# Moving copies, norms and transposes between engines' queues in a fused attention and feed-forward kernel

### Which function is being tuned?

```python
def attn(x):                       # 16 heads of 64
    q, k, v = x @ Wq, x @ Wk, x @ Wv          # per head
    qf, kf = elu(q) + 1, elu(k) + 1
    kv, z = sum_s(kf^T v), sum_s(kf)
    ctx = (qf @ kv) / (qf . z + 1e-6)
    return ctx @ Wo
x = x + layernorm(attn(layernorm(x)))
x = x + layernorm(tanh(layernorm(x) @ weight @ aux_weight1 @ aux_weight2 + bias))
```

### What was edited?

The copy of the transposed feed-forward input from PSUM to SBUF (`xn2t`) moves from ScalarE to VectorE for sequence 0. In the slots with a tile of x, GpSimd runs the norm of x (`norm1`) ahead of the small operations of the other norms, and TensorE runs its transposes (`t1`) between the two halves of the attention instead of after it. The attention denominators of the last two groups go to the other half of PS_H, and the wait for their copy moves to the second half of the feed-forward. At the end, the second last tile's copy goes first on ScalarE, and the last tile's transposes come after the feed-forward matmuls of the second last.

```diff
     def ps_den(b):
-        return PS_A[0:16, 512:1024] if b == 0 else PS_H[0:16, 0:512]
+        if b == 0:
+            return PS_A[0:16, 512:1024]
+        return PS_H[0:16, 512:1024] if b >= 6 else PS_H[0:16, 0:512]
...
+        def turned2(g):
+            return (v_t2, g + 1) if g < NT else (a_t2, g + 1 - NT)
...
+                if T >= B0 and k_tile(T + 1) is not None:
+                    norm1(k_tile(T + 1))
+                if k_tile(T - 1) is not None:
+                    for g in b_tiles(T)[:1]:
+                        rstd2(g)
                 if b_tile(T - 3) is not None:
                     rstd4(s - 3)
-                for g in b_tiles(T)[:1]:
-                    rstd2(g)
+                if k_tile(T - 1) is None:
+                    for g in b_tiles(T)[:1]:
+                        rstd2(g)
                 if b_tile(T - 3) is not None and s - 3 < NG - 1:
                     shift4(s - 3)
-                if T >= B0 and k_tile(T + 1) is not None:
-                    norm1(k_tile(T + 1))
...
-            def attend(g):
+            def attend(g, u):
...
                 for h in range(2):
+                    if h and u is not None:
+                        t1(u)
                     for c in range(NCH):
...
             def ffn_half(g, h, b, u):
                 if h == 0:
-                    e.wait_ge(a_t2, g + 1)
+                    e.wait_ge(*turned2(g))
...
-                    if b is not None:
+                    if b is not None and b < 6:
                         e.wait_ge(a_den, b + 1)
...
                 elif g + 1 < NT:
-                    e.wait_ge(a_t2, g + 2)
+                    e.wait_ge(v_t2, g + 2)
+                elif b is not None and b >= 6:
+                    e.wait_ge(a_den, b + 1)
...
-                if T >= B0 and k_tile(T) is not None:
-                    t1(k_tile(T))
...
-                if b_tile(T - 1) is not None and s - 1 >= NT:
+                if b_tile(T - 1) is not None and NT <= s - 1 < NG - 1:
                     t2(s - 1)
                 if b_tile(T - 2) is not None:
                     ffn_half(s - 2, 1, b, k_tile(T))
+                if s - 1 == NG - 1:
+                    t2(s - 1)
...
+            def xn2t(g):
+                e.wait_ge(p_t2, g + 1)
+                if g >= 2:
+                    e.wait_ge(p_h, g - 1)
+                e.tensor_copy(xn2t_b[g % 2][:], ps_turn2(g)).then_inc(v_t2, 1)
...
+                if b_tile(T - 1) is not None and s - 1 < NT:
+                    xn2t(s - 1)
                 for g in b_tiles(T)[:1]:
                     resid(g)
...
-                for g in b_tiles(T - 1)[1:]:
-                    square3(g)
+                if s - 1 == NG - 2:
+                    xn2t(s - 1)
...
                 if b_tile(T - 3) is not None and k_tile(T - 1) is None:
                     square4(s - 3)
+                for g in b_tiles(T - 1)[1:]:
+                    square3(g)
                 for g in b_tiles(T)[:1]:
                     square2(g)
+                if den_at(T) is not None and T >= B0:
+                    den_out(den_at(T))
                 if b_tile(T - 3) is not None and k_tile(T - 1) is not None:
                     square4(s - 3)
-                if den_at(T) is not None and T >= B0:
-                    den_out(den_at(T))
-                if b_tile(T - 1) is not None and s - 1 < NT:
-                    xn2t(s - 1)
...
-                if b_tile(T - 1) is not None and s - 1 >= NT:
+                if b_tile(T - 1) is not None and s - 1 >= NT and s - 1 != NG - 2:
                     xn2t(s - 1)
```

More of the change, by code:

```diff
@@ L231, in build_nc @@
         v_kv = sem("dve_kv_half")
+        v_t2 = sem("dve_xn2t")
         a_t2 = sem("act_xn2t")
@@ L532, in t1 @@
                     elif g == B0 + 6:
-                        e.wait_ge(a_t2, s - 1)
+                        e.wait_ge(v_t2, s - 1)
                 for c in range(NCH):
@@ L671, in attend @@
                 if g > NT + 1:
-                    e.wait_ge(a_t2, g - 1)
+                    e.wait_ge(a_t2, g - 1 - NT)
                 for h in range(2):
+                    if h and u is not None:
+                        t1(u)
                     for c in range(NCH):
@@ L712, in _ @@
                 for g in b_tiles(T)[:1]:
-                    attend(g)
+                    attend(g, k_tile(T))
                 if b is not None and T >= B0:
@@ L741, in _ @@
                     ffn_half(s - 2, 1, b, k_tile(T))
+                if s - 1 == NG - 1:
+                    t2(s - 1)
                 for g in b_tiles(T)[1:]:
-                    attend(g)
+                    attend(g, None)
                 if kvs[2] is not None:
@@ L977, in xn2t @@
                     e.wait_ge(p_h, g - 1)
+                if g == NT:
+                    e.wait_ge(v_t2, NT)
                 e.activation(xn2t_b[g % 2][:], ps_turn2(g), AF.Copy).then_inc(a_t2, 1)
```

### Where does the old version spend its time?

One profiled execution on the slowest core, in us unless ns is written; L12 is line 12 of the kernel. 1 busy time (PEld: TensorE's weight loads), 2 busy tenths in 40 slices (PEclk: granted clock), 3 DMA queues, 4 the chain that ended last, 5 costly groups with the idle time before them and its releaser, 6 DMA issues.

```text
span 510.9 us, 10179 instructions; the slowest of 8 cores (507.0 to 511.2 us)
## 1 busy us (share of the span) xinstructions
PE 407.4 (80%) x2960; PEld 208.6 (41%) x3008; DVE 273.6 (54%) x327; ACT 363.9 (71%) x510; POOL 300.8 (59%) x489
## 2 busy tenths in 40 slices
PE   0444598988788859896887889998998998999962
PEld 0334455545444434442443444443443443444431
DVE  3354478988689453456643373564463545252323
ACT  1657667996788356687657878896887886766753
POOL 4666756873333355447766566466567575667653
PEclk9999999999999989999798999999999999999977
DMA  7999995551521346325322623453362643633203
GB/s 184 261 249 263 238 263 196 175 185 67 156 89 44 123 99 194 116 95 149 142 82 86 165 86 103 110 164 124 115 198 108 175 157 125 188 147 126 83 34 130
DMA packets 29877, 73.98 MB, mean 145 GB/s; under 512 B 4480, under 2 KB 12800, under 8 KB 29824
## 3 DMA queue, kind: packets, MB, share of 16 engines
q1 hardware_dynamic: 22848, 51.85, 32.0%
q10 hardware_dynamic: 4608, 16.78, 9.9%
q0 software_dynamic: 2368, 4.72, 6.3%
HBM read 60.88 MB, written 16.91 MB: 152 GB/s over the span
## 4 chain that ended last, share of the span: by engine, by line
PE 33%; issue 20%; ACT 14%; POOL 13%; DVE 9%; DMA 8%; ACTq 1%; POOLq 1%; DVEq 0%; SPq 0%
PE PS_H L508 14%; PE PS_A L508 8%; DMA first<-x 5%; POOL r_s L400 5%; PE PS_G L508 4%; DVE big_aq L841 4%; PE PS_K L508 3%; POOL ve_s L398 3%; DMA xb_b<-wt 3%; ACT exq_b L971 2%; DVE kf_b L780 2%; ACT junk_b L1027 2%; POOL big_aq L471 2%; ACT junk_b L1036 1%; POOL mb_s L466 1%
## 5 line engine op out<-in xcount | busy, mean ns | idle before, releaser
L508 PE MATMUL PS_H<-big_wt,xn2t_b 128*128 128x512 bf16 x425 | 106.3, 396 | 16.1 <-ACT xn2t_b L978 8.1
L400 POOL TENSOR_TENSOR r_s<-ve_s,pw_s 128x1 f32<-128x1 f32 x128 | 80.9, 632 | 19.6 <-POOL ve_s L398 0.9
L841 DVE SCALAR_TENSOR_TENSOR big_aq<-PS_A,r_s,xb_b 128x1024 f32<-128x1024 f32 x24 | 30.8, 1284 | 95.9 <-POOL r_s L400 95.9
L398 POOL TENSOR_SCALAR ve_s<-ss_s 128x1 f32<-128x1 f32 x96 | 26.1, 272 | 90.8 <-ACT junk_b L1036 44.7
L508 PEld LDWEIGHTS PS_H<-big_wt,xn2t_b 128*128 128x128 bf16 x432 | 42.0, 101 | 67.2 <-issue 28.2
L508 PE MATMUL PS_A<-big_a,qf_b 128*128 128x512 bf16 x244 | 58.4, 392 | 7.1 <-DVE big_aq L841 6.6
L1036 ACT ACTIVATE junk_b<-big_aq,nm_s 128x1024 bf16<-128x1024 f32 x32 | 36.8, 1151 | 33.4 <-DVE big_aq L841 33.3
L780 DVE SCALAR_TENSOR_TENSOR kf_b<-ex_b,kf_b 128x1024 bf16<-128x1024 bf16 x32 | 45.1, 1410 | 19.8 <-ACT ex_b L961 19.4
L788 DVE SCALAR_TENSOR_TENSOR qf_b<-exq_b,qf_b 128x1024 bf16<-128x1024 bf16 x32 | 44.4, 1387 | 10.5 <-ACT exq_b L971 10.4
L848 DVE SCALAR_TENSOR_TENSOR big_aq<-big_aq,r_s 128x1024 f32<-128x1024 f32 x31 | 39.6, 1278 | 17.9 <-POOL big_aq L442 17.9
L471 POOL TENSOR_SCALAR big_aq<-big_aq,r_s,mb_s 128x1024 bf16<-128x1024 f32 x32 | 42.2, 1320 | 7.8 <-POOL mb_s L466 7.1
(11 more groups left out here) (112 smaller groups left out, 775.9 us busy)
## 6 DMA issues: line engine op xcount, KB each, us to landing
first<-x ACTq DMA_DIRECT2D x32, 512.0 KB, 5.7
xb_b<-x SPq DMA_DIRECT2D x32, 512.0 KB, 3.6
y<-big_aq SPq DMA_DIRECT2D x31, 512.0 KB, 3.0
rdbc_b<-rden_scratch SPq DMA_DIRECT2D x16, 512.0 KB, 7.1
xb_b<-wt SPq DMA_DIRECT2D x8, 512.0 KB, 13.0
xb_b<-wo SPq DMA_DIRECT2D x8, 512.0 KB, 8.0
big_a<-a POOLq DMA_DIRECT2D x1, 2048.0 KB, 41.4
big_aq<-a POOLq DMA_DIRECT2D x1, 2048.0 KB, 74.1
```

The source lines that it names most:

```text
L398: small(e.tensor_scalar(ve, var, scale, float(EPS_LN), ALU.mult, ALU.add))
L400: return e.tensor_tensor(dst, ve, pw_s[:], ALU.pow)
L508: return e.matmul(out, lhsT, rhs, start=start, stop=stop, skip_group_check=True)
L841: e.scalar_tensor_tensor(x1_b[g % 5], ps_att(g)[:], r2_s[g % 2][:], xb_b[xb_index(g) % 3][:], ALU.mult, ALU.add).then_inc(v_x1, 1)
```

### What were the times without the change?

| | |
|---|---|
| median of 3 runs | 513.39 us (513.37 to 513.61) |
| the profiled execution | 513.45 us |
| its span on the core shown | 510.9 us (cores 507.0 to 511.2) |
| TensorE matmul busy | 407.4 us (80%) |
| ScalarE busy | 363.9 us (71%) |
| GpSimd busy | 300.8 us (59%) |
| VectorE busy | 273.6 us (54%) |
| chain that ended last, by engine | PE 33%, issue 20%, ACT 14%, POOL 13%, DVE 9%, DMA 8% |

### What was predicted before the run?

The prediction took the chain freeing sequence 0's single attention buffer to set the slot. Gains of 8 us net there and 3 us in the tail, less 1 for slow matmuls, gave 503 us, range 495 to 510.

### Faster or slower?

The kernel now needs 3.6% less time.

The changed kernel takes 495.34 us (median of 4 runs, 494.22 to 495.75), where the kernel before took 513.50 us on the same chip: a ratio of 0.9638 (95% interval 0.9618 to 0.9659), about 18.6 us less. The forecast was 503 us with a range of 495 to 510; 0.9638 of the 513.39 us known at the time is 494.8 us. Executions in which the cores of one die ran longer at a lower granted clock are left out of every median and ratio in this document.

A forecast was written before the change was run, and what follows sets the result against it.

The forecast's parts named there:

- The attention's single buffer: Sequence 0: attention of tile g+1 waits for tile g's square sum, inverse deviation and residual add; that chain sets the slot.
- the square on ScalarE that stood behind the copy of the transposed x: Eight slots with x: the square starts 1.57 us late behind ScalarE's copy; the change takes that off each slot.
- the feed-forward norm that stood behind the norm of x: GpSimd: the feed-forward norm could start at 248.90 but waits until 251.54, 2.64 us on the feed-forward's branch.
- the norm of x would come to stand in front of a ready inverse deviation: GpSimd, eight slots: a cost within the 3 us; worst case eight times 2.64, 21 us, less gains, about 517 us.
- the 3 us that the forecast took off: Sequence 0: deduction for slots where the norm of x precedes a ready inverse deviation, and for VectorE's new copies.
- 1.4 us a slot, 11 us: Gain counted over the eight slots with a tile of x, the two branches (1.57 and 2.64 us) overlapping.
- 8 us net for sequence 0: Gain of 11 us in the eight slots with x, less 3 us; the other slots were given nothing.
- the sixteen copies taken from ScalarE: Other slots of sequence 0: ScalarE, relieved of the copies, was not alone the limit there; counted as nothing.
- the last sixteen matmuls start 3 us earlier: Tail: with the copy ahead, the last sixteen matmuls can start near 495.5 instead of 498.73, counted as 3 us.
- 1 us for slow matmuls: Deduction from the total 11 us gain for matmuls that may still run slowly.
- The forecast of 10 us: Whole kernel: 11 us together from sequence 0 (8) and tail (3), less 1 for slow matmuls.
- the 2 us counted for the tail: Tail: 3 us for the earlier last sixteen matmuls, less 1 us for matmuls that may still run slowly.

The follow-up runs named there:

- all four kernels with a part undone: Changed kernel with one part put back: transposes of x 501.8 us; GpSimd's order 502.01 us; sixteen copies on ScalarE 500.31 us; tail and last two denominators 496.09 us.

### Why the prediction had the side right and the size too small

**The main cause.** The kernel became 18 us faster because, in the eight slots of sequence 0 that carry a tile of x, the attention and what follows it no longer stand so long in line behind the work on x; 14.0 us of the 17.7 us of the two traces lie there. It is two queues in two places. In the first four of these slots (0 to 3) it is TensorE's: with the transposes of x moved into the attention, and nothing else, these four slots went from 44.73 to 37.69 us and the kernel took 0.9845 of its time, 8.0 us less. In the other four (6 to 9) it is GpSimd's: with its old order put back into the changed kernel these four went from 46.99 to 56.29 us, and the attention stood 9.3 us, halfway through, for the normalised x. The early norm alone gained 2.1 us in all (4.63 in slots 6 to 9, with 2.40 lost in slots 4 and 5), and the moved transposes alone nothing in slots 6 to 9; there the move needs the early norm.

**What was right.** The attention's single buffer, the square on ScalarE that stood behind the copy of the transposed x, and the feed-forward norm that stood behind the norm of x were named, and the runs show each. That the norm of x would come to stand in front of a ready inverse deviation was named as well: in slot 7 it does so for 2.81 us, and with GpSimd's order put back slots 0 to 3 got 1.7 us shorter and slots 4 and 5 0.9, together near the 3 us that the forecast took off.

**The step that failed: one slot's numbers for all eight.** The forecast read slot 7 (the square of the attention 1.57 us late on one branch, the feed-forward norm 2.64 us on the other), took 1.4 us a slot, 11 us, and took off 3 us: 8 us net for sequence 0. Measured, sequence 0 gave 14.4 us: 14.0 in the eight slots and 2.0 in slots 10 to 15, less 1.6 in slots 4 and 5. Slot 7 itself gained 0.23 us. The gain is in slots that look different: slots 0 and 8, which also hold denominators, got 2.66 and 4.28 us shorter, slot 6 2.76. Slot 0 before, in the timeline (the denominators are PS_H<-qf_b,zblk_b):

```profile
169.49 3.61 PE L508 MATMUL PS_A<-big_a,qf_b 128*128 128x512 bf16 x16
173.03 1.89 PE L508 MATMUL PS_H<-qf_b,zblk_b 128*16 128x512 bf16 x8
174.86 0.62 PE L535 MATMUL PS_H<-eye_b,first 128*128 128x128 bf16 x8
175.69 1.02 ACT L943 ACTIVATE xnt<-PS_H 128x1024 bf16<-128x1024 bf16 x1 [4.81 <-PE PS_H L535]
176.60 1.02 ACT L1027 ACTIVATE junk_b<-PS_A 128x1024 bf16<-128x1024 f32 x1
```

and in the changed kernel:

```profile
171.19 0.61 PE L546 MATMUL PS_H<-eye_b,first 128*128 128x128 bf16 x8
171.63 1.89 PE L519 MATMUL PS_A<-big_a,qf_b 128*128 128x512 bf16 x8
172.00 1.02 ACT L968 ACTIVATE xnt<-PS_H 128x1024 bf16<-128x1024 bf16 x1 [1.40 <-PE PS_H L546]
173.45 1.89 PE L519 MATMUL PS_H<-qf_b,zblk_b 128*16 128x512 bf16 x8
173.67 1.02 ACT L1054 ACTIVATE junk_b<-PS_A 128x1024 bf16<-128x1024 f32 x1 [0.65 <-PE PS_A L519]
```

Before, the transposes stood behind the attention and behind 1.89 us of denominators, so that the square came 3.50 us after the attention's end (173.10 to 176.60), not 1.57 as in slot 7. After, it comes 0.15 us behind it (173.52 to 173.67), while the denominators still run. The slot went from 10.81 to 8.15 us.

**A term that was missing: the clock.** The forecast counted waits in these slots and no change of pace. But in the eight slots the same matmuls kept TensorE busy 78.1 us before and 73.7 after, at a mean granted clock of 0.92 and 0.91 of 2.4 GHz before (slots 0 to 3 and 6 to 9) and 0.96 in both after: up to 4.4 of the 14.0 us. What such a difference is worth shows between the cores of one execution, with GpSimd's old order put back: slots 6 to 9 took 53.8 to 54.0 us on the three cores whose TensorE was busy 40.5 to 40.6 us there, and 56.0 to 57.2 on the five where it was busy 43.6 to 45.2. Nothing was tried with the clock held, so how much of the gain is the clock's alone stays open.

**A term set to nothing: the copies.** The forecast gave nothing for the sixteen copies taken from ScalarE, because ScalarE alone was not the limit. With the copies back on ScalarE the changed kernel took 0.9749 of the time before instead of 0.9638, 5.7 us; in the slots of the traced core it is 3.6 us, 2.0 of them in slots 0 to 3 and 1.4 in slots 10 to 15, which carry no x (3.0 there on most cores). An engine busy 71% of the time can still be the one that is waited for where its operations stand in a queue of fixed order.

**The tail: the matmuls came earlier, the end did not.** The forecast let the copy go ahead that TensorE waited for, so that the last sixteen matmuls start 3 us earlier, and took off 1 us for slow matmuls. They do start earlier: 14.95 us after the start of the last attention, where it was 18.90. But with the order of the tail and the last denominators' place put back together the kernel took 496.09 us, 0.7 us more and within the intervals. The denominators account for 1.17 us of slots 16 to 30; from the last attention to the end it takes as long in either order (29.93 and 29.98 us). What failed here is the path: the forecast took TensorE for what ends last. On six of the eight cores of the changed kernel the last matmul ends 18.6 us after the start of the last attention, on the other two 21.4, where the sixteen ran at a lower clock; the end comes after 30.0 to 30.3 us on all. The last tile's `tanh` on core 5, and then on core 7 (timeline):

```profile
473.76 3.61 PE L519 MATMUL PS_K<-big_wt,xn2t_b 128*128 128x512 bf16 x16 [1.43 <-ACT xn2t_b L1005]
478.27 1.28 DVE L871 SCALAR_TENSOR_TENSOR big_aq<-big_aq,r_s 128x1024 f32<-128x1024 f32 x1 [2.42 <-POOL big_aq L449]
479.65 1.02 ACT L1037 ACTIVATE big_aq<-PS_K 128x1024 f32<-128x1024 f32 x1 [1.15 <-DVE big_aq L871]
...
485.07 1.02 ACT L1037 ACTIVATE big_aq<-PS_K 128x1024 f32<-128x1024 f32 x1 [1.86 <-PE PS_K L519]
```

On core 5 the sixteen matmuls end at 477.37, and the `tanh` waits 2.28 us longer, for the last norm of an earlier tile (VectorE's L871, which waited for GpSimd's L449). From 473.3 us on the chain that ended last on core 5 goes through those last norms, handed from GpSimd to VectorE to ScalarE, and through no matmul; on core 7 the slow matmuls end a chain just as long. The 1.39 us that the traced core gained there is luck of the clock: of the kernel before five cores, with TensorE busy 18.0 to 18.1 us in it, took 31.3 to 31.5 us from the last attention to the end, and three, with 16.6 us for the same matmuls, 29.9 to 30.1.

**Luck in the sum.** The forecast of 10 us is 8 too small. Sequence 0 is short by 6.4 us, and sequence 1, with 1.6 us mostly from the last denominators' place, was left out; the 2 us counted for the tail do not come from its new order, so that an error the other way hides a part of the rest.

**Left open.** The early place of the denominators' copy on ScalarE, ahead of the last norm's square, was kept in all four kernels with a part undone and was not tried by itself. TensorE's feed-forward waited for this copy 5.3 us in the kernel before, 2.30 of it in slot 8 and 0.67 in slot 4, and not at all in the changed one; how much of the 4.28 us of slot 8 belongs to it is not shown. Time differences come from the slowest core of several runs and slot sums from one traced core; they agree to 1 or 2 us, not better.

### What carries over to other kernels?

Where every engine takes its work in a fixed order, look in each kind of slot for what stands in line in front of the operation that frees a buffer, and price each kind from its own rows: the slot with an extra piece of work (here the denominators) may hold much of the gain. Moving a consumer earlier (transposes into the middle of the attention) pays only where its producer's queue is early as well; check both queues slot by slot. Before counting on an earlier last matmul, follow what else must end: here the last norms took as long. Busy shares of whole engines show none of this.

### What was not expected of the hardware?

The pace of the last sixteen matmuls differs between cores of one execution. Stretches of the changed kernel, core 7 (columns: PE, PEld, DVE, ACT and POOL busy us, then the granted clock, DMA share, GB/s):

```profile
471.28:474.90 3.62, 3.62 (x17) 1.47 (x15) 0.11 (x1) 3.33 (x7) 1.01 (x3) 1.00 0.00 0
476.30:478.40 2.10, 0.61 (x8) 0.46 (x8) 0.00 (x0) 1.02 (x1) 1.43 (x4) 0.76 0.00 0
478.47:484.92 6.45, 6.44 (x16) 2.11 (x16) 2.57 (x2) 2.36 (x4) 4.99 (x7) 0.55 0.20 81
```

and core 5:

```profile
471.60:473.70 2.10, 0.61 (x8) 0.46 (x8) 0.00 (x0) 1.02 (x1) 1.43 (x4) 1.00 0.00 0
473.76:477.37 3.61, 3.61 (x16) 1.47 (x16) 1.29 (x1) 1.22 (x3) 2.92 (x5) 1.00 0.18 71
```

The two cores did the same before it: sixteen matmuls, then 2.10 us with 0.61 us of TensorE work. On core 7 the granted clock fell in that stretch and stood at 0.55 through the next, mostly the lower level of 1.2 GHz (6.45 us); on core 5 it stayed at 1.00, 2.4 GHz (3.61 us). Cores 1 and 7 were slow in this way, the other six not. In the kernel with the old tail it was the eight matmuls after the wait of 3.89 us that ran slowly, at 0.59, and the last sixteen were at 1.00:

```profile
473.20:477.00 3.80, 0.00 (x1) 0.00 (x0) 0.00 (x0) 3.56 (x6) 1.67 (x4) 1.00 0.00 0
477.09:480.10 3.01, 3.01 (x10) 1.19 (x11) 0.00 (x0) 2.00 (x4) 2.32 (x5) 0.59 0.00 0
482.66:486.28 3.62, 3.62 (x17) 1.47 (x15) 1.28 (x1) 2.36 (x4) 1.49 (x3) 1.00 0.36 144
```

So on cores 1 and 7 the clock fell later, under more matmuls. It did not set the time: from the last attention to the end core 7 took 29.98 us with its slow matmuls and core 5 30.0 with its fast ones. Core 7 ends 4.7 us after core 5 because it began slot 0 2.9 us later and took 1.7 us more in slots 10 to 15.
